# Router logits with the router's columns as weights, and a turn back through a copy

**Trace summary.** The page is one execution under the profiler, slowest core; times in us unless marked ns, Lnnn a source line. Parts: engine busy times, 40 slices in busy tenths (PEclk is TensorE's granted clock), DMA queues, the critical chain, the costliest instruction groups (busy, mean ns, idle before and its releaser), DMA issues.

```text
span 3114.4 us, 73726 instructions
## 1 busy us (share of the span) xinstructions
PE 3018.9 (97%) x22944; PEld 2800.4 (90%) x22944; DVE 2782.3 (89%) x7881; ACT 2058.3 (66%) x3818; POOL 1387.3 (45%) x1166
## 2 busy tenths in 40 slices
PE   6996899999999999999999999999999999999998
PEld 6895799999999999999999999999999999999997
DVE  5787999999999999999999999999999999999984
ACT  6673666666666666676666666666666666667664
POOL 0004654544544455544545545454445545544430
PEclk9997999999999999999999999999999999999999
DMA  8887877777776777767777677677777777776750
GB/s 248 248 236 235 307 231 233 224 230 231 233 230 224 237 224 233 228 228 227 235 230 231 227 230 230 223 231 230 232 235 230 229 232 229 228 229 227 230 162 14
DMA packets 247780, 703.03 MB, mean 226 GB/s; under 512 B 41115, under 2 KB 74803, under 8 KB 247355
## 3 DMA queue, kind: packets, MB, share of 16 engines
q0 software_dynamic: 165888, 604.05, 60.1%
q1 hardware_dynamic: 81851, 98.46, 10.4%
HBM read 647.54 MB, written 54.87 MB: 226 GB/s over the span
## 4 chain that ended last, share of the span: by engine, by line
PE 86%; ACT 5%; DVE 3%; DMA 2%; SPq 2%; issue 2%; ACTq 0%; DVEq 0%; POOL 0%
PE ps L953 24%; PE ps L968 23%; PE ps L984 22%; PE ps L925 11%; ACT moe L473 2%; DMA sets<-xc 2%; PE ps L1025 2%; SPq L261 1%; PE ps L938 1%; DVE samp L676 1%; PE ps L1037 1%; ACT h_hi L485 1%; ACT work L393 1%; PE ps L878 1%; PE ps L1011 0%
## 5 line engine op out<-in xcount | busy, mean ns | idle before, releaser
L354 POOL DMA_INDIRECT work<-table,set_a x576 | 672.9, 1168 | 943.1 <-DVE samp L676 600.3
L354 POOL DMA_INDIRECT work<-table,set_b x576 | 712.1, 1236 | 680.4 <-DVE samp L676 571.7
L519 ACT ACTIVATE sT_hi<-ps 128x512 fp32r<-128x512 f32 x576 | 344.8, 599 | 815.3 <-PE ps L925 815.1
L953 PE MATMUL ps<-cw,sT_hi 128*128 128x256 f32 x4608 | 867.4, 285 | 0.3 <-ACT sT_lo L446 0.2
L953 PEld LDWEIGHTS ps<-cw,sT_hi 128*128 128x128 f32 x4608 | 739.2, 189 | 38.4 <-DVE sT_lo L682 2.2
L968 PE MATMUL ps<-tnT_hi,big 128*128 128x512 f32 x2048 | 765.1, 414 | 1.8 <-ACT moe L488 1.8
L984 PE MATMUL ps<-big,h_hi 128*128 128x256 f32 x4096 | 746.8, 280 | 6.1 <-DVE moe L714 6.0
L676 DVE SCALAR_TENSOR_TENSOR samp<-work,set_a,samp 128x256 f32<-128x256 f32 x1728 | 720.8, 476 | 7.3 <-ACT samp L440 4.2
L676 DVE SCALAR_TENSOR_TENSOR samp<-work,set_b,samp 128x256 f32<-128x256 f32 x1728 | 717.1, 476 | 3.9 <-ACT samp L440 0.8
L984 PEld LDWEIGHTS ps<-big,h_hi 128*128 128x128 f32 x4096 | 637.6, 188 | 15.6 <-issue 5.4
L953 PE MATMUL ps<-cw,sT_lo 128*128 128x256 f32 x2304 | 651.1, 283 | 0.0
(11 more groups left out here) (114 smaller groups left out, 3303.5 us busy)
## 6 DMA issues: line engine op xcount, KB each, us to landing
table<-work SPq DMA_DIRECT2D x128, 256.0 KB, 4.2
work<-in_x SPq DMA_DIRECT2D x32, 512.0 KB, 4.9
xc<-in_x SPq DMA_DIRECT2D x32, 512.0 KB, 5.8
out<-moe SPq DMA_DIRECT2D x64, 256.0 KB, 3.0
work<-table,set_a POOLq DMA_INDIRECT x576, 5.2
work<-table,set_b POOLq DMA_INDIRECT x576, 5.3
moe<-in_w SPq DMA_DIRECT2D x2, 2048.0 KB, 8.8
sets<-xc SPq DMA_DIRECT2D x32, 90.0 KB, 4.1
```

What stands on the lines that cost most here:

```text
L354: pool.indirect_dma_start(out=work[:, n % SLOTS, :], out_offset=None, in_=table_flat, in_offset=bass.IndirectOffsetOnAxis(ap=set_sb[n // H ...
L519: act.activation(sT_hi[:, m % 2, :, :, :].rearrange("p q k n -> p (q k n)"), bank(m % 2), ACT.Copy).then_inc(s_shi, 1)
L953: ins = pe.matmul(ps[:, 2 + j // 2, (j % 2) * C:(j % 2 + 1) * C], h[:, m % 2, q, k, :], cw[:, t, k, part * C:(part + 1) * C], start=False, ...
```

**Old kernel.**

- median of 3 runs: 3118.8 us
- profiled execution: 3116.2 us, span 3114.4 us
- TensorE (PE) busy: 3018.9 us, 97%
- VectorE (DVE) busy: 2782.3 us, 89%
- ScalarE (ACT) busy: 2058.3 us, 66%
- mean granted clock of TensorE: 0.992 of full speed
- chain that ended last: PE 86%, ACT 5%, DVE 3%
- TensorE's waits of 600 to 3000 us: 8.8 us in 28 waits, the longest 0.3 us

**Reference program.**

```python
def _moe(tokens, router_w, w1, b1, w2, b2):
    logits = tokens @ router_w.T                       # N x 8
    probs = jax.nn.softmax(logits, axis=-1)
    rw, re = jax.lax.top_k(probs, 2)
    rw = rw / jnp.maximum(rw.sum(-1, keepdims=True), 1e-12)
    combine = zeros((N, 8)).at[arange(N)[:, None], re].set(rw)
    out = tokens
    for e in range(8):
        h = jax.nn.gelu(tokens @ w1[e] + b1[e], approximate=False)
        out = out + combine[:, e:e + 1] * (h @ w2[e] + b2[e])
    return out

x = x + deform_conv(ln_c(x), weight, bias, offset_w, offset_b)
t = to_tokens(x)
x = from_tokens(t + _moe(ln_t(t), ...))
```

**Modification.** The router's columns become the weights and the tokens move: four matmuls of 512 columns write the logits transposed, 16 rows (eight of the high parts, eight of the low) by 512 tokens, into bank 7. ScalarE copies them to SBUF in its step 6, into the space of `tn`. In its own step 6, behind the convolution's matmuls, TensorE multiplies each tile's 16 x 128 block by a 16 x 8 matrix of two stacked identities, which turns it back and adds the two parts. VectorE's step 7 then reads the logits in PSUM, without the reduce that added the parts.

```diff
--- before.py
+++ after.py
@@ -109,8 +109,10 @@
         stats = sm(0, 24).rearrange("p (j s) -> p j s", j=TILES)
         mv = sm(24, 8).rearrange("p (j s) -> p j s", j=TILES)
         var_eps, std, rstd, shift, rstd1 = sm(32, 4), sm(36, 4), sm(40, 4), sm(44, 4), sm(320, 4)
-        lg, lm, ex, pr, top, eq1, eq2, comb = [
-            sm(48 + 32 * n, 32).rearrange("p (j e) -> p j e", j=TILES) for n in range(8)]
+        lm, ex, pr, top, eq1, eq2, comb = [
+            sm(80 + 32 * n, 32).rearrange("p (j e) -> p j e", j=TILES) for n in range(7)]
+        sel_lg = sm(48, NE)[0:2 * NE, :]
+        lgT = moe[0:2 * NE, 2, 0:TOK]
         topi_f = sm(304, 8).rearrange("p (j e) -> p j e", j=TILES)
         topw = sm(312, 8).rearrange("p (j e) -> p j e", j=TILES)
         mx, ssum, rsum, s2, s2m, rs2 = [sm(324 + 4 * n, TILES) for n in range(6)]
@@ -149,7 +151,7 @@
         s_conv = sem("s_conv"); s_ev = sem("s_ev"); s_xc = sem("s_xc"); s_xT = sem("s_xT"); s_cb = sem("s_cb")
         s_ve = sem("s_ve"); s_std = sem("s_std"); s_nb = sem("s_nb"); s_tn = sem("s_tn"); s_tnT = sem("s_tnT")
         s_tnhi = sem("s_tnhi"); s_tnneg = sem("s_tnneg"); s_tnlo = sem("s_tnlo")
-        s_rt = sem("s_rt"); s_lm = sem("s_lm"); s_ex = sem("s_ex"); s_comb = sem("s_comb")
+        s_rt = sem("s_rt"); s_lgc = sem("s_lgc"); s_lgs = sem("s_lgs"); s_sel = sem("s_sel"); s_lm = sem("s_lm"); s_ex = sem("s_ex"); s_comb = sem("s_comb")
         s_init = sem("s_init"); s_cT = sem("s_cT"); s_cTs = sem("s_cTs"); s_b2hi = sem("s_b2hi"); s_b2raw = sem("s_b2raw"); s_b2 = sem("s_b2"); s_combhi = sem("s_combhi"); s_comb24 = sem("s_comb24")
         s_l1 = sem("s_l1"); s_g = sem("s_g"); s_hlo = sem("s_hlo"); s_l2 = sem("s_l2"); s_y2d = sem("s_y2d")
         s_f = sem("s_f"); s_fin = sem("s_fin"); s_out = [sem("s_out0"), sem("s_out1")]
@@ -454,6 +456,9 @@
                 if a == A_STAT + 4:
                     act.wait_ge(s_tnneg, g + 1)
                     act.activation(tnT_lo[:, :, :], ps[:, 4:6, :], ACT.Copy).then_inc(s_tnlo, 1)
+                if a == A_L1 + 1:
+                    act.wait_ge(s_lgc, g + 1)
+                    act.activation(lgT, ps[0:2 * NE, 7, :], ACT.Copy).then_inc(s_lgs, 1)
                 if a == A_SOFT - 1:
                     act.wait_ge(s_lm, g + 1)
                     act.activation(ex, lm, ACT.Exp).then_inc(s_ex, 1)
@@ -715,7 +720,8 @@
                                                    acc[:, j, :], ALU.mult, ALU.add)
                 ins.then_inc(s_y2d, 1)
 
-            NB_STEP = 29
+            NB_STEP = 28
+            lg = ps[:, 7, 0:TILES * NE].rearrange("p (j e) -> p j e", j=TILES)
 
             def bc(t):
                 return t.rearrange("p (j a) -> p j a", a=1).broadcast_to([P, TILES, NE])
@@ -746,10 +752,6 @@
                 if a == A_SOFT - 1:
                     if r == 1:
                         dve.wait_ge(s_rt, g + 1)
-                        ch(dve.tensor_reduce(lg, ps[:, 7, 0:TILES * 2 * NE].rearrange("p (j h e) -> p j e h", j=TILES, h=2),
-                                             AX.X, ALU.add))
-                    if r == 2:
-                        ch.wait()
                         ch(dve.tensor_reduce(mx, lg, AX.X, ALU.max))
                     if r == 3:
                         ch.wait()
@@ -842,6 +844,8 @@
                 if prev:
                     assert ch.n == NB_STEP, ch.n
 
+            dve.tensor_tensor(sel_lg, cst[0:2 * NE, C_ID:C_ID + NE], cst[0:2 * NE, C_ID + NE:C_ID + 2 * NE],
+                              ALU.add).then_inc(s_sel, 1)
             phase_b(0, True, False, False, True)
             phase_b(1, True, True, False)
             with dve.Fori(2, G) as i:
@@ -1019,13 +1023,18 @@
                     pe.wait_ge(s_tnlo, g + 1)
                     if gpos:
                         pe.wait_ge(s_cTs, g)
+                    for k in range(CC):
+                        for t in (tnT_hi, tnT_lo):
+                            ins = pe.matmul(ps[0:2 * NE, 7, :], rw[:, k, :], t[:, k, :],
+                                            start=k == 0 and t is tnT_hi, stop=k == 1 and t is tnT_lo)
+                    ins.then_inc(s_lgc, 1)
+                    hidden(g, 0)
+                if a == A_L1 + 1:
+                    pe.wait_ge(s_lgs, g + 1)
                     for j in range(TILES):
-                        for k in range(CC):
-                            for t in (tnT_hi, tnT_lo):
-                                ins = pe.matmul(ps[:, 7, j * 2 * NE:(j + 1) * 2 * NE], t[:, k, j * P:(j + 1) * P],
-                                                rw[:, k, :], start=k == 0 and t is tnT_hi, stop=k == 1 and t is tnT_lo)
+                        ins = pe.matmul(ps[:, 7, j * NE:(j + 1) * NE], lgT[:, j * P:(j + 1) * P], sel_lg,
+                                        start=True, stop=True)
                     ins.then_inc(s_rt, 1)
-                    hidden(g, 0)
                 if 0 <= a - A_L2 < 16:
                     expert_out(g, a - A_L2)
                 c = a - A_FIN
@@ -1060,6 +1069,7 @@
 
             phase_b(0, True, False, False, True)
             pe.wait_ge(s_elo, 2)
+            pe.wait_ge(s_sel, 1)
             phase_b(1, True, True, False)
             with pe.Fori(2, G) as i:
                 phase_b(i, True, True, True)
```

**After the run.** Run time went up by 3.2%.

The changed kernel takes 3218.92 us (median of 5 runs, 3216.62 to 3223.94) against 3119.34 us for the kernel before (3118.49 to 3120.91, 5 runs beside it): a ratio of 1.032, 95% interval 1.0309 to 1.0331, slower by 99.6 us, or 3.1 us for each of the 32 groups.

The account below looks back on a forecast made before the run. TensorE was taken to bound the kernel; 1.8 us for later transposes (0.28 us gain counted) and 0.6 us for softmax steps made about 2.4 us a group, 77 us over 32 groups: 3195 us, range 3168 to 3222.

Parts of the forecast that it names:

- later transposes: Pair 7's transposes in TensorE: start near 1501.85 us instead of 1500.03, 1.8 us later, with the 0.28 us gain already counted.
- That TensorE would stand for VectorE's corners: Pair 7: VectorE waits in order for logits from the end of TensorE's step 6, about 1499.75 us, delaying its corners.
- 1.91 us was reckoned for VectorE's work there: VectorE, from its reduce to the end of pair 7's third corner: 1.91 us, 1494.52 to 1496.43 us before the change.
- an expected saving of 0.28 us: TensorE per group: shorter router matmuls less the added turning matmuls gain about 0.28 us, 9 us over 32 groups.
- That VectorE runs about two pairs ahead: VectorE against TensorE in the kernel before: a lead of about two pairs, so its semaphores cost little.
- The four wide router matmuls: TensorE's router: four matmuls of 512 columns at about 0.99 us replace a group's sixteen at 1.70 us.
- The four turning matmuls: Added TensorE matmuls: 0.43 us for four, estimated at the 0.106 us of one old router matmul.
- That ScalarE's copy falls into idle time: ScalarE's added copy of the logits: falls when ScalarE is idle; no cost was given.
- the softmax steps eating into VectorE's lost lead: Heavy softmax steps after pair 7: with VectorE's lead gone they eat more, 0.6 us added a group.
- The lead of 0.47 us read at pair 10: VectorE at pair 10 before the change: only 0.47 us ahead, 1513.69 against 1514.16 us; support for the added 0.6 us.

**Why the prediction was right, and where it missed.**

**The main cause.** The change makes the router's logits ready at the end of TensorE's step 6 instead of in its step 5, and VectorE waits for them in its own program ahead of two corners (weighted samples) that TensorE's next transposes need. VectorE stands 5.58 us, TensorE 1.87 us, once in each group; at this gap TensorE's clock mostly falls to 1.2 GHz for some 3 us, which makes the next step about 1.4 us longer in the mean. With VectorE's wait moved behind the corners, and all else of the change kept, the kernel took 3123.54 us, 5.8 us above the kernel before instead of 99.6; with the old router kept and only its signal given late it took 3205.64 us.

The measured 3218.92 us lies inside the range of 3168 to 3222 us, near its upper end, and 24 us above the forecast of 3195 us. The wait and the path were foreseen; that the time fell inside the range is partly luck. A group was to cost 2.4 us more, 1.8 us for later transposes and 0.6 us for a term that did not show. It cost about 3.3 us: 1.90 us for later transposes and about 1.4 us for the clock, which had no term. Point by point:

- *That TensorE would stand for VectorE's corners, because VectorE takes the logits in order ahead of them:* right. The transposes of pair 7 come 1.90 us later than before, where 1.8 us was forecast; from the end of the turn to the transposes it took 1.87 us, where 1.91 us was reckoned for VectorE's work there. That the two sums come so close is luck: 1.91 us less an expected saving of 0.28 us is 1.63 us, the start that was forecast (1501.85 against 1500.03 us) holds another 0.19 us that no step of it names, and the saving did not come. The Trainium skill, in "Trainium Architecture — The Big Picture", section "Inside one NeuronCore", says that every engine has an instruction stream of its own and that the engines synchronize only through semaphores; the trace agrees, as the 5.58 us wait on one semaphore held back corners that had nothing to do with the logits.
- *That VectorE runs about two pairs ahead, so that its waits cost little:* in the kernel before they did cost little (TensorE's matmuls waited 8.8 us from 600 to 3000 us), but in time the lead was less than a step. VectorE was done with pair 7's corners at 1496.43 us, 3.60 us ahead of their transposes at 1500.03 us, and the new wait of 5.58 us is longer than that.
- *The four wide router matmuls (512 columns) at 0.99 us, in place of sixteen at 1.70 us:* right in size. The four take 0.94 us (1533.79 to 1534.73 us), and step 5 is 0.85 us shorter, 0.09 us of it in the six hidden-layer matmuls behind them (1.39 against 1.48 us).
- *The four turning matmuls at 0.43 us, by the price of an old router matmul:* mis-sized by half. They are plain float32, and the trace shows eight matmul records for the four of them, 0.11 us each, 0.88 us in all. So the new matmuls gain TensorE nothing (-0.85 + 0.88 us), where 0.28 us a group was expected. The trace of before had the sign of it: its float32 matmuls on the offsets (L892), 768 by the program, stand there as 1536 records.
- *That ScalarE's copy falls into idle time:* right; it took 0.59 us behind a stretch in which ScalarE had stood 1.93 us, and the kernel with the corners put first kept it at a cost of 5.8 us for the whole change.
- *0.6 us a group for the softmax steps eating into VectorE's lost lead:* wrong. Step 8 takes 4.96 us as before, and TensorE's matmuls have one wait a group for corners and no more. The lead of 0.47 us read at pair 10 did not bind: two waits that VectorE had before, 0.66 us for the exponential and 1.02 us for the activated hidden values, are gone once VectorE runs later, and pair 10's corners were done 1.02 us ahead of their transposes (1557.72 against 1558.74 us). With the gap filled by matmuls, where TensorE kept its full clock, that lead was 0.39 us, and steps 7 and 8 took 4.25 and 4.96 us. Late softmax steps showed only in the kernel with the corners put first, at some 0.2 us a group, and there by way of ScalarE's activation.
- *What stood in its place:* the clock, which the prediction left out. Step 7 grew from 4.26 to some 5.7 us, much of it at 1.2 GHz. The 0.6 us that was added for a wrong reason is less than half of the 1.4 us that was missing, which is why the forecast came out low. With TensorE's gap filled by eight useless matmuls the step went back to 4.25 us and the kernel to 3175.84 us.

In the trace the granted clock has two levels: 0.50 from 1544.5 to 1547.5 us in the group looked at, and 1.00 from 1530 to 1543 us. In "TensorE: Matmul & The Clock Gate", section "What's actually happening", the Trainium skill says that the array's default state is the throttled one and that activity releases it, with two states, 1.2 and 2.4 GHz. The trace agrees on the two levels, and filling the gap with matmuls was enough to keep the clock at the upper one.

**What to carry to other kernels.**

When a result is made by another route, ask first when it is ready and where, in the order of the engine that takes it, the wait for it stands; work that another engine needs soon should stand ahead of that wait, and moving one wait (with the subtraction that follows it) behind two corners was worth 95 us here. Price a gap of a TensorE-bound kernel by its length plus what the clock may cost with it, here 1.87 us and about 1.4 us. Count a plain float32 matmul by the records that the trace shows for one, not by the lines of the program.

**What the hardware showed unexpectedly.**

A gap of less than 2 us, once in 90 us, was enough to lower TensorE's clock, with TensorE busy on both sides of it. Where it fell was not the same in all groups of the changed kernel. Of the 29 groups counted in which it fell, it did so behind the gap in 15, mostly 1.2 to 1.4 us after work had begun again, and within the gap in 14, 0.4 to 0.8 us ahead of the transposes. One of the 14, its transposes behind the gap, then stretches with the granted clock (PEclk):

```profile
1452.76 1.12 PE L929 MATMUL ps<-cst,samp 128*128 128x128 f32 x4 [1.87 <-DVE samp L681]
```

```profile
core 0: us, PE busy (x) PEld busy (x) DVE busy (x) ACT busy (x) POOL busy (x), PEclk, DMA share, GB/s
1450.00:1452.00 2.00, 0.89 (x9) 0.80 (x7) 1.08 (x4) 0.29 (x1) 0.00 (x0) 1.00 0.00 0
1452.00:1453.00 1.00, 0.24 (x1) 0.25 (x2) 1.00 (x4) 0.16 (x1) 0.00 (x0) 0.56 0.00 0
1453.00:1455.00 2.00, 2.00 (x8) 1.71 (x8) 2.00 (x6) 1.15 (x3) 1.30 (x1) 0.50 0.00 0
```

The clock is low as the transposes begin, and they take 1.12 us, against 0.65 us in the group where it fell later. In the one group with a step 7 of 7.03 us the low stretch was about 7 us long.

Whether it fell was not settled by the length of the gap alone: at gaps of 1.87 us it fell in 29 of 30 groups, at gaps of 1.99 us in the kernel with only the signal late in 12 of 30. Just ahead of the gap TensorE did eight small float32 matmuls in 0.88 us in the one and a single matmul of 16 columns in the other; whether that decides it was not tried, and it stays open.
